# Sum and relu of a graph network's messages: one operation of 2048 columns per turn in place of two of 1024

### Which function is being tuned?

```python
# layers 0 and 1, after h = relu(layernorm(x))
msg = relu(h[src] + edge_attr)                       # 100000 x 128
agg = segment_sum(msg, dst, num_segments=6250)
h = (h + agg) @ W1 + b1
h = relu((h - mean(h)) * rsqrt(var(h) + 1e-5) * gamma + beta)
h = relu(relu(h @ W2 + b2))
# x = x + h; then layers 2 and 3 on relu(layernorm(x))
agg = segment_sum(h[src], dst, num_segments=6250)
h = relu(((1 + eps) * h + agg) @ wa.T + ba) @ wb.T + bb
```

### What does the change do?

In layers 0 and 1 the sum of a turn becomes one VectorE operation on all 2048 columns, and the relu one ScalarE operation. With them the semaphores become one per turn: VectorE waits for all 16 gathers of a turn in place of 8 and then 8; GpSimd waits for the sum of two turns before once, ahead of the first gather of a turn, in place of once per half; TensorE's wait is for one relu in place of two. What is computed stays the same.

```diff
--- before.py
+++ after.py
@@ -312,7 +312,7 @@
 
 
 
-        gathered = [[sem(f"gathered{q}_{h}") for h in range(WINDOWS)] for q in range(2)]
+        gathered = [sem(f"gathered{q}") for q in range(2)]
         ea_loaded = [sem(f"ea_loaded{t}") for t in range(RING)]
         summed = sem("summed")
         msg_ready = sem("msg_ready")
@@ -499,16 +499,15 @@
                 pool.wait_ge(table_written, 16 * GROUPS * (layer + 1))
                 for n in range(layer * TURNS, (layer + 1) * TURNS):
                     for u in range(SLOTS):
-                        h = u // len(HALVES[0])
-                        if n >= 2 and u == HALVES[h][0]:
-
-                            pool.wait_ge(summed, (n - 2) * WINDOWS + h + 1)
+                        if n >= 2 and u == 0:
+
+                            pool.wait_ge(summed, n - 1)
                         for j in range(EPP):
                             s = (n % TURNS) * SLOTS + u
                             nc.gpsimd.indirect_dma_start(
                                 xg[:, n % 2, u, j, :], None, table,
                                 bass.IndirectOffsetOnAxis(ap=src_all[:, s, j:j + 1], axis=0),
-                            ).then_inc(gathered[n % 2][h], 16)
+                            ).then_inc(gathered[n % 2], 16)
             rounds = load_rounds(pool)
             skipped, left, use = load_plan(pool)
             for layer in range(2, LAYERS):
@@ -561,10 +560,9 @@
                             act.wait_ge(count_stored[k % 2], 16 * (k // 2))
                         act.copy(count_out[:, k % 2, :], psA[:, :, :].rearrange("p k c -> p (k c)")[:, 0:CB]
                                  ).then_inc(count_evicted, 1)
-                    for h, slots in enumerate(HALVES):
-                        half = ea[:, t, slots[0]:slots[-1] + 1, :, :].rearrange("p u j d -> p (u j d)")
-                        act.wait_ge(summed, n * WINDOWS + h + 1)
-                        act.activation(half, half, ACT.Relu).then_inc(msg_ready, 1)
+                    turn = ea[:, t, :, :, :].rearrange("p u j d -> p (u j d)")
+                    act.wait_ge(summed, n + 1)
+                    act.activation(turn, turn, ACT.Relu).then_inc(msg_ready, 1)
 
             def first_indices():
 
@@ -816,12 +814,10 @@
                 for n in range(layer * TURNS, (layer + 1) * TURNS):
                     count_cells(n)
                     dve.wait_ge(ea_loaded[n % RING], 32 * (n // RING + 1))
-                    for h, slots in enumerate(HALVES):
-                        half = ea[:, n % RING, slots[0]:slots[-1] + 1, :, :].rearrange("p u j d -> p (u j d)")
-                        dve.wait_ge(gathered[n % 2][h], 16 * EPP * len(slots) * (n // 2 + 1))
-                        nc.vector.tensor_tensor(
-                            half, half, xg[:, n % 2, slots[0]:slots[-1] + 1, :, :].rearrange("p u j d -> p (u j d)"),
-                            ALU.add).then_inc(summed, 1)
+                    turn = ea[:, n % RING, :, :, :].rearrange("p u j d -> p (u j d)")
+                    dve.wait_ge(gathered[n % 2], 16 * EPP * SLOTS * (n // 2 + 1))
+                    nc.vector.tensor_tensor(turn, turn, xg[:, n % 2, :, :, :].rearrange("p u j d -> p (u j d)"),
+                                            ALU.add).then_inc(summed, 1)
                     edge_windows(layer, n)
                 end = (layer + 1) * TURNS
                 for h, q in enumerate((end % 2, 1 - end % 2)):
@@ -1141,7 +1137,7 @@
             def edge_windows(layer, n):
 
                 q, t = n % 2, n % RING
-                pe.wait_ge(msg_ready, (n + 1) * WINDOWS)
+                pe.wait_ge(msg_ready, n + 1)
                 with pe.Fori(0, rounds) as r:
                     pe.wait_ge(hot_set[q], pe.snap(rounds * (n // 2) + r + 1))
```

### What does the profiler show before the change?

How to read it: one execution, slowest core, us unless ns; L and a number is a source line. 1 busy time by engine, 2 the same in 40 slices (tenths; PEclk the granted TensorE clock), 3 DMA queues, 4 the chain that set the end, 5 groups by cost and what they waited for, 6 DMA issues and landing times.

```text
span 2919.1 us, 35003 instructions
## 1 busy us (share of the span) xinstructions
PE 1852.2 (63%) x11585; PEld 1500.1 (51%) x11585; DVE 1580.7 (54%) x1984; ACT 533.8 (18%) x700; POOL 2029.1 (70%) x2092
## 2 busy tenths in 40 slices
PE   2556465555555464555555555455567999989998
PEld 2444343443434343343343434343437999779997
DVE  6656666665756544666565656565564222442223
ACT  3111111111111222111212122222252000120001
POOL 2777777777777736777777777777705777467774
PEclk8777777878778777878878788878878999999999
DMA  5333333334343323443434344444315666366664
GB/s 167 102 116 105 112 119 104 122 101 130 108 128 116 126 76 108 133 132 117 145 125 145 123 154 130 159 127 160 120 41 182 192 191 201 120 202 193 203 192 134
DMA packets 226377, 398.41 MB, mean 136 GB/s; under 512 B 42248, under 2 KB 130140, under 8 KB 226276
## 3 DMA queue, kind: packets, MB, share of 16 engines
q1 hardware_dynamic: 159716, 260.72, 26.0%
q0 software_dynamic: 66560, 136.45, 16.9%
HBM read 335.20 MB, written 61.81 MB: 136 GB/s over the span
## 4 chain that ended last, share of the span: by engine, by line
POOL 57%; issue 20%; PE 16%; DVE 2%; DMA 2%; ACT 1%; SPq 1%; DVEq 0%; POOLq 0%; ACTq 0%
POOL xg L508 53%; PE psA L1171 9%; POOL xg L529 5%; PE psG L1186 3%; DMA xg<-node_table,idx 2%; PE psG L1233 1%; PE psA L1241 1%; ACT rows_h L552 0%; PE psG L1152 0%; SPq L393 0%; DVE hid L890 0%; PE psG L1263 0%; PE psA L1250 0%; DVE xp_room L703 0%; DVE rows_h L732 0%
## 5 line engine op out<-in xcount | busy, mean ns | idle before, releaser
L508 POOL DMA_INDIRECT xg<-node_table,src_all x1568 | 1537.6, 981 | 577.2 <-issue 477.7
L1152 PE MATMUL psG<-hid,xp_room 128*128 128x160 f32 x3136 | 648.4, 384 | 827.8 <-DVE hid L786 827.8
L1152 PEld LDWEIGHTS psG<-hid,xp_room 128*128 128x128 f32 x3136 | 625.2, 260 | 867.5 <-issue 867.5
L529 POOL DMA_INDIRECT xg<-node_table,idx x512 | 488.6, 954 | 280.2 <-issue 266.7
L822 DVE TENSOR_TENSOR xp_room<-xp_room,xg 128x1024 f32<-128x1024 f32 x196 | 238.9, 1219 | 692.3 <-DMA xg<-node_table,src_all 692.3
L811 DVE TENSOR_SCALAR cells<-psG,cell_all 128x1862 f16<-128x1862 int16 x528 | 584.7, 1166 | 0.0
L1137 PE MATMUL psA<-cells,xp_room 128*128 128x512 f16 x2112 | 446.2, 360 | 129.8 <-ACT count_out L562 129.8
L1171 PE MATMUL psA<-cells,xp_room 128*128 128x228 f16 x4704 | 481.7, 262 | 26.4 <-DVE xp_room L896 21.1
L1171 PEld LDWEIGHTS psA<-cells,xp_room 128*128 128x128 bf16 x4704 | 451.4, 96 | 50.6 <-issue 32.0
L1137 PEld LDWEIGHTS psA<-cells,xp_room 128*128 128x128 f16 x2112 | 200.8, 98 | 348.3 <-ACT count_out L562 159.8
L562 ACT CAST count_out<-psA 128x1862 f16<-128x1862 f32 x96 | 164.3, 1711 | 958.3 <-PE psA L1137 958.3
(11 more groups left out here) (124 smaller groups left out, 595.4 us busy)
## 6 DMA issues: line engine op xcount, KB each, us to landing
xp_room<-in_edge_attr_dram SPq DMA_DIRECT2D x98, 768.0 KB, 4.6
cells<-count_store SPq DMA_DIRECT2D x32, 1425.0 KB
count_store<-count_out SPq DMA_DIRECT2D x96, 465.5 KB, 3.2
cells<-count_store SPq DMA_DIRECT2D x32, 1368.0 KB
xp_room<-in_edge_attr_dram SPq DMA_DIRECT2D x98, 256.0 KB, 5.0
xg<-node_table,src_all POOLq DMA_INDIRECT x1568, 2.5
node_table<-rows_h SPq DMA_DIRECT2D x48, 256.0 KB, 2.3
xg<-node_table,idx POOLq DMA_INDIRECT x512, 2.5
```

The source lines that it names most:

```text
L508: nc.gpsimd.indirect_dma_start(xg[:, n % 2, u, j, :], None, table, bass.IndirectOffsetOnAxis(ap=src_all[:, s, j:j + 1], axis=0),).then_inc ...
L529: nc.gpsimd.indirect_dma_start(xg[:, 0, u, j, :], None, table, bass.IndirectOffsetOnAxis(ap=idx[:, u, j:j + 1], axis=0),).then_inc(row_gat ...
L1152: last = nc.tensor.matmul(psG[:, q, h * WIN:(h + 1) * WIN], ea[:, t, u, j, :], hot[:, q, u, j, :], start=(u == slots[0] and j == 0), stop= ...
```

### How long did it take before?

| what | value |
|---|---|
| time before, median of 3 | 2919.48 us (2912.77 to 2921.68) |
| profiled execution, its own time | 2920.89 us |
| span of the profile | 2919.1 us |
| GpSimd (POOL) busy | 2029.1 us, 70% |
| TensorE (PE) busy | 1852.2 us, 63% |
| VectorE (DVE) busy | 1580.7 us, 54% |
| ScalarE (ACT) busy | 533.8 us, 18% |
| granted TensorE clock, mean | 0.836 of full speed |

### What was expected?

The prediction took GpSimd's gathers of node rows to bound the first two layers; 2919.5 us plus 2.4 us for two layer ends gave about 2922 us, stated as 2921 us, range 2908 to 2932.

### Faster or slower?

Run time went up by 2.7%.

| | before | after |
|---|---|---|
| time, median of 8 runs each | 2920.58 us | 2999.31 us |
| ratio to before | 1 | 1.0274, 95% interval 1.0262 to 1.0287 |
| span of the profiled execution | 2919.1 us | 2998.2 us |

The kernel became slower by 2.7%, some 79 us. First the page after: chain by line, the gathers, the sum, the relu and the one-hot among the groups, in the columns of the earlier trace rows.

A forecast was written before the change was run, and what follows sets the result against it.

The forecast's parts named there:

- The gathers set the pace, at 20.6 us per turn: Layers 0 and 1: GpSimd's gathers and their issue take 20.6 us per turn; VectorE, ScalarE and TensorE have slack.
- The buffer is freed late: GpSimd's buffer: freed 2.4 us after the sum starts, wanted some 20 us after, so the wait stays hidden.
- The joined sum costs at most 2.44 us: VectorE, layers 0 and 1: two sums of 1.22 us joined take at most 2.44 us, on an engine with slack.
- Two layer ends cost 1.2 us each: Ends of layers 0 and 1: the joined sum ends up to 1.2 us later, delaying the one-hot; together +2.4 us.
- The strongest way to the other side: Gathers: without the early half-turn sum, turns shorten 0.1 to 0.15 us, ending near 2908 us; faster by over 0.3%: 0.14.
- Slower would need a wait of GpSimd on the joined sum: GpSimd's wait for the sum: the only way to slower, opposed by slack of over 10 us; chance of slower 0.13.
- The relu: ScalarE, layers 0 and 1: two relus of 1.06 us joined take at most 2.12 us, hidden behind the one-hot at layer ends.

### Why was the prediction wrong?

The prediction was 2921 us, 2908 to 2932, no change (its own sum, 2919.5 + 2.4, gives 2922); the kernel took 2999.31 us against 2920.58.

**Main cause.** In the first two layers the pace is set by GpSimd's gathers, and a gather that begins while VectorE adds two operands in SBUF is held until that addition ends. The sum of 1024 columns took 1.22 us, that of 2048 takes 2.29 us. A gather that nothing holds takes 0.945 us, and "held time" here is what gathers took beyond that, over the 98 turns of both layers. By the timelines a gather is held if it begins in the time from about 0.05 us after the sum's start to about 0.12 us before its end. For a sum of 1.22 us that is some 1.05 us, and gathers begin 1.25 us apart, so such a sum can find room between two of them; for one of 2.29 us it is 2.12 us, and there is always a gather in it. By how long after the start of the latest gather the sum began (each row within 0.05 us), the sums of both timelines give (3 to 36 sums in a cell):

| sum begins after the gather's start by | delay with 1024 columns, mean | delay with 2048 columns, mean |
|---|---|---|
| 0.1 us | 0.01 us | 1.01 us |
| 0.5 us | 0.31 us | 1.42 us |
| 1.0 us | 0.84 us | 1.92 us |

The two columns differ by 1.0 to 1.1 us throughout, the extra length of the sum. Of the 196 short sums, 78 began between 0.05 us before and 0.25 us after a gather's start, and 75 of these cost less than 0.1 us; the long sums cluster in the same place (48 of 98 up to 0.2 us after one) and each costs 1 us there. Held time per turn rose from 0.55 us (two sums) to 1.13 us (one), from 54.2 to 110.3 us over both layers. That it is the two SBUF operands was shown by an operation as long, at the same place, with a constant in PSUM in place of the gathered rows: held time 0.2 us, kernel 2900.88 us. That it is not the reading of the gathers' own buffer is shown by the kernel before: in layers 2 and 3 eight gathers began under subtractions of two other tiles in SBUF, and all eight were held until 0.82 us after their end, while none of the 195 that began inside the one-hot of 2.86 us, with one operand in PSUM, took over 0.96 us. That it is the length of one operation was shown by the same addition as four operations of 512 columns behind the same waits: held 11.9 us and 2916.88 us, although VectorE worked longer.

The Trainium skill, "SBUF — State Buffer", section "Who interferes with whom", has the rule that a VectorE instruction with two SBUF inputs contends with a GpSimd instruction that reads SBUF, and that the shared pair of ports is an exclusive lock and not a split of bandwidth. On the side of the gather the traces agree: it reads its indices in SBUF, it ended 0.83 us after the sum's end (818.23 and 819.06), and with one operand in PSUM it passed untouched. On the side of the sum they don't show a lock for the whole of a gather: 72 of the 98 long sums began while a gather was running, and none took over 2.30 us.

**Second cause, of a smaller part.** The change also put the gathers of a turn on one semaphore in place of two, so on two in all in place of four. With that GpSimd pauses 1.7 to 2.7 us beyond its usual 0.3 once every 112 gathers, 12 times, 24.7 us with two small ones. With four semaphores, VectorE waiting for both halves of a turn, and all else as changed, the pauses were gone and the kernel took 2989.91 us, ratio to before 1.0224 in place of 1.0274; that leaves the joined sum with most of the loss. With GpSimd waiting twice per turn instead, they stayed (3002.70 us).

Point by point:

- *The gathers set the pace, at 20.6 us per turn, and the other engines have slack.* Right, and the gathers kept 53% of the chain. The 20.6 us already held a clue: 16 undisturbed gathers at 1.25 us (0.94 and 0.30 before the next) are 20.0 us, and the rest was held gathers, which the mean of 981 ns against the usual 947 shows too.
- *The buffer is freed late, but the wait stays hidden behind over 10 us of slack.* Right: no time of GpSimd is put down to the sum.
- *The joined sum costs at most 2.44 us, on an engine with slack, so nothing of it is on the path.* This is the step that failed. The 2.29 us fitted, but an operation of the engine with slack took time from the engine without it: 1.13 us of held gather per turn, where two short sums took 0.55 us.
- *Two layer ends cost 1.2 us each.* From the last sum's start to TensorE's windows the time grew by 0.45 us at the end of layer 0 and 0.09 us at the end of layer 1, so this term was too large, by an amount that hardly counts. The relu hid behind the one-hot, as said.
- *The strongest way to the other side: the early half-turn sum stretches neighbouring gathers, and without it a turn is 0.1 to 0.15 us shorter.* The contact between sum and gather was the one that decides, but the prediction only counted the early sum as taken away. Its columns moved into one operation whose hold is longer than two short ones together: +0.58 us per turn. "Slower would need a wait of GpSimd on the joined sum" was wrong with it.
- *The relu.* Right that it is free: joined alone the kernel took 2922.39 us, ratio 1.001 (1.0 to 1.0019).

The sum of the traces: held gathers +56.1 us and pauses +24.4 us make 80.5 us. The undisturbed starts came 1.248 us apart in place of 1.251 us, which takes some 4 us back, and leaves the 76.5 us that the gathers' rows show. The last 2.6 of the 79.1 us of span lie outside the gathers of layers 0 and 1 and were not followed up. Left open is why the semaphores bring pauses: the runs changed only their number together with the run of gathers on each (16 in a row or 8), not how many gathers count on one.

### What carries over to other kernels?

When GpSimd's gathers set the pace, the length of each VectorE operation with two SBUF operands matters and not VectorE's total. Keep it well below the spacing of the gathers, or put one operand in PSUM, and don't join such operations to save their fixed cost. With starts 1.25 us apart, two sums of 1.22 us per turn cost 54.2 us in the two layers, four sums of 512 columns 11.9 us. Compare the mean duration of the pacing instruction with its median (here 981 against 947 ns); here the gap between them was held gathers, so ask what stretches some of them and what the change does to it. Merging semaphores of gathers is not free either: look for new gaps at a fixed count of gathers.

### What did the runs show of the hardware that was not expected?

- An addition of two float32 tiles in SBUF holds a gather that begins under it; the gather is done 0.81 to 0.83 us after the addition ends. So do subtractions of two other tiles in SBUF (eight gathers, 0.82 us). The other way round nothing is held: long sums that began under a running gather took at most 2.30 us. Between additions that follow each other directly GpSimd is let in: a run of four that took 2.54 us cost the gather inside it 0.12 us.
- An addition of the same size with one operand in PSUM (2287 ns) holds none: held time 0.2 us in 98 turns.
- With the gathers on two semaphores instead of four, GpSimd pauses ahead of the 114th gather and every 112 after it (at the 786th, just behind the start of layer 1, only 0.3 us), 1.7 to 4.2 us at a time, in all five kernels of this study with two semaphores; in the three with four semaphores there is none.
